# Three-attention transformer block on one core: stacks of 75 rows, the causal mask inside VectorE's maximum, and another opening

### What does this kernel compute?

```python
# first layer, per batch
scores = where(mask == 0, -1e9, q @ k.T / sqrt(8))
e = exp(scores - max(scores)) * mask
x = layer_norm((e / (sum(e) + 1e-9)) @ v @ Wo.T + bo + x) * ln_g + ln_b
# second layer, per batch
h = ln(x, ln1_g, ln1_b)
q, k, v = rope(h @ wq + bq) * 8 ** -0.5, rope(h @ wk + bk), h @ wv + bv
x = x + softmax(where(tril, q @ k.T, -inf)) @ v @ wo + bo
h = ln(x, ln2_g, ln2_b)
q, k, v = rope(h @ wq2 + bq2) * 8 ** -0.5, rope(ctx @ wk2 + bk2), ctx @ wv2 + bv2
x = x + softmax(q @ k.T) @ v @ wo2 + bo2
out = x + gelu(ln(x, ln3_g, ln3_b) @ fc1_w + fc1_b) @ fc2_w + fc2_b
```

### Which lines change?

It has six parts.

- The maximum's three rows move from 96, 104 and 112 to 72, 73 and 74. The matmuls for the maxima read 72 rows in place of 96, and those for the exponentials 75 in place of 128. The fills of the rows from 64 up, by ScalarE for queries and keys and by VectorE for the context's keys, are replaced by transfers of rows of ones.
- The first item has code of its own: keys come before queries, VectorE makes all of its splits, and six of the nine query copies are issued by ScalarE's queue. The first weights, inputs and vectors arrive in smaller pieces over two queues.
- TensorE runs 5 matmuls of 512 columns before the first weights are there, and 26 behind the first query matmul, that nothing reads.
- In the causal items the units of one head (query tiles 2 and 3, of 384 and 512 keys) lose the mask matmul. VectorE runs one fused instruction there, which adds a mask from SBUF, multiplies by -1 and takes the minimum.
- GpSimd adds the next bias only once VectorE's normalisation has read the rows.
- TAKES is another order of the steps.

```diff
--- before.py
+++ after.py
@@ -43,10 +43,11 @@
 PARTS_OF = ((0,), (1, 2))
+FIRST_Q_BY = {"act": ((0,), (1,)), "sp": ((), (2,))}
 BLOCKS = PARTS * PARTS
 STACK = BLOCKS * HD
-M_ROW = 96
-M_STEP = 8
+M_ROW = STACK
+WITH_M = M_ROW + PARTS
...
@@ -56,12 +57,13 @@
 NEVER = -3.0e38
-ONES_PAIR = float(np.array([0x3F803F80], np.uint32).view(np.float32)[0])
+LARGEST = float(np.finfo(np.float32).max)
 SCALE = float(np.float32(1.0) / np.sqrt(np.float32(HD)))
 (W_Q0, W_K0, W_V0, W_O0, W_Q1, W_K1, W_V1, W_O1, W_Q2, W_K2, W_V2, W_O2) = range(12)
-W_FIRST = W_V0 + 1
+W_FIRST, W_NEXT = W_K0 + 1, W_V0 + 1
+WARM_EARLY, WARM_LATE = 5, 26
 W_FC1, W_FC2, N_W = 12, 12 + NF, 12 + 2 * NF
...
@@ -120,12 +122,15 @@
     plain = n // B == LAYER0
+    if n == 0:
+        return [("kc0", 0, 0), ("q0", 0, 0), ("kc_parts", 0, 0), ("kc_parts", 0, 1), ("q_parts", 0, 0), ("q_parts", 0, 1),
+                ("masks", 0, 0)]
     out = [("q0" if plain else "q", n, 0), ("q_parts", n, 0), ("q_parts", n, 1)]
...
         out += [("kc0" if plain else "kc", n, 0), ("kc_parts", n, 0), ("kc_parts", n, 1)]
-    return out + ([("masks", 0, 0)] if n == 0 else [])
+    return out
...
@@ -182,14 +187,14 @@
 TAKES = (
-    "ppppppppMMpMMMppppMpMMMpMMMMMvvMMMpMApAMAAAMpMAMpMAAMMApAMAAMAMMMAMpAMMAAMMcpAccMAApcAcApAAMcMApMcAA"
...
+    "pppppppppppMMMpMMMMMMpMMMMMpvvMMpMMAMMpAMpMAApApMMAAAMMAMpAAAAMMMAMMAMpAMpAMcAcAAcpAMpMcvcpAAcAMMAcA"
...
@@ -257,7 +262,7 @@
         causal = sb("causal", [P, P], BF16)
-        causal_t = sb("causal_t", [P, P], BF16)
+        later = sb("later", [P, S])
         bias16 = sb("bias16", [P, T, SK], BF16)
...
@@ -384,69 +390,62 @@
-        def rest_words(stacked):
-            return stacked[REST_ROW:P].bitcast(F32)
+        def stack_parts(queue, dst, parts, of_query, split_to, count, done, which=range(PARTS)):
+            for part in which:
+                queue.wait_ge(split_to, (count - 1) * SPLIT + PART_AT[part])
+                for other in range(PARTS):
+                    c = part * PARTS + other if of_query else other * PARTS + part
+                    queue.dma_start(dst[c:STACK:BLOCKS], parts[:, part, :]).then_inc(done, 16)
...
         def _(sp):
-            def inputs(b):
-                sp.dma_start(x_tr[b][:], x_t[b]).then_inc(inputs_in[b], 16)
-                sp.dma_start(ctx_tr[b][:], ctx_t[b]).then_inc(inputs_in[b], 16)
             def residual(b):
...
             sp.dma_start(w[:, 0:W_FIRST], weights[:, 0:W_FIRST]).then_inc(first_in, 16)
-            inputs(0)
-            sp.dma_start(vec[:], vectors).then_inc(first_in, 16)
+            sp.dma_start(ctx_tr[0][:], ctx_t[0]).then_inc(ctx_in[0], 16)
+            sp.dma_start(vec[:], vectors).then_inc(vec_in, 16)
             sp.dma_start(mask_i, mask.rearrange("(t p) k -> p t k", p=P)).then_inc(masks_in, 16)
             sp.dma_start(mask_ti, mask_t).then_inc(masks_in, 16)
-            inputs(1)
-            inputs(2)
-            sp.dma_start(row[:], rows.partition_broadcast(P)).then_inc(rows_in, 16)
-            def stack_parts(dst, parts, of_query, split_to, count, done, which=range(PARTS)):
-                for part in which:
-                    sp.wait_ge(split_to, (count - 1) * SPLIT + PART_AT[part])
-                    for other in range(PARTS):
-                        c = part * PARTS + other if of_query else other * PARTS + part
-                        sp.dma_start(dst[c:STACK:BLOCKS], parts[:, part, :]).then_inc(done, 16)
-            sp.wait_ge(kc_set, Q_RING)
-            sp.wait_ge(qk_set, 1)
+            sp.dma_start(w[:, W_FIRST:W_NEXT], weights[:, W_FIRST:W_NEXT]).then_inc(first_in, 16)
+            for later in (1, 2):
+                sp.dma_start(ctx_tr[later][:], ctx_t[later]).then_inc(ctx_in[later], 16)
+            sp.wait_ge(ones_set, 1)
+            for ring in kc_st:
+                sp.dma_start(ring[M_ROW:WITH_M], ones_rows[:, 0:SK]).then_inc(kc_ones, 16)
...
                 a, b = n // B, n % B
-                if kind == "q_parts":
-                    if n < Q_RING:
-                        sp.wait_ge(qk_set, n + 1)
-                    elif k == 0:
+                if kind == "q_parts" and n == 0:
+                    stack_parts(sp, q_st[0], q16[0], True, q_split, 1, q_stacked[0], FIRST_Q_BY["sp"][k])
+                elif kind == "q_parts":
+                    if n >= Q_RING and k == 0:
                         sp.wait_ge(pv_done, pv_at(n - Q_RING + 1, 0))
-                    stack_parts(q_st[n % Q_RING], q16[n % RING], True, q_split, n + 1, q_stacked[n % Q_RING],
+                    stack_parts(sp, q_st[n % Q_RING], q16[n % RING], True, q_split, n + 1, q_stacked[n % Q_RING],
                                 PARTS_OF[k])
                     if (n, k) == (1, 1):
+                        for ring in k_st:
+                            sp.dma_start(ring[M_ROW:WITH_M], ones_rows[:]).then_inc(k_ones, 16)
                         for later in range(B):
...
-                    stack_parts(kc_st[n % Q_RING], kc16, False, kc_split, kc_splits(n), kc_stacked[n % Q_RING],
+                    stack_parts(sp, kc_st[n % Q_RING], kc16, False, kc_split, kc_splits(n), kc_stacked[n % Q_RING],
                                 PARTS_OF[k])
                 if kind == "k_stack":
-                    if k_fills(n) == 1:
-                        sp.wait_ge(qk_set, Q_RING + RING)
-                    else:
+                    if k_fills(n) > 1:
                         sp.wait_ge(pv_done, pv_at(n - RING + 1, 0))
-                    stack_parts(k_st[n % RING], k16, False, k_split, n - SELF * B + 1, k_stacked[n % RING])
+                    stack_parts(sp, k_st[n % RING], k16, False, k_split, n - SELF * B + 1, k_stacked[n % RING])
                 if kind == "turn_max":
                     sp.wait_ge(e_done, E_AT[at] + 1)
-                    sp.dma_start(q_st[n % Q_RING][M_ROW:M_ROW + PARTS * M_STEP:M_STEP], m_tr[n % RING][:]).then_inc(m_stacked[n % RING], 16)
+                    sp.dma_start(q_st[n % Q_RING][M_ROW:WITH_M], m_tr[n % RING][:]).then_inc(m_stacked[n % RING], 16)
                     if n == 0:
-                        sp.dma_start(w[:, W_FIRST:N_W], weights[:, W_FIRST:N_W]).then_inc(rest_in, 16)
-                        inputs(3)
+                        sp.dma_start(w[:, W_NEXT:N_W], weights[:, W_NEXT:N_W]).then_inc(rest_in, 16)
+                        sp.dma_start(x_tr[3][:], x_t[3]).then_inc(x_t_in[3], 16)
+                        sp.dma_start(ctx_tr[3][:], ctx_t[3]).then_inc(ctx_in[3], 16)
                         sp.dma_start(tab[:], rope).then_inc(tab_in, 16)
...
@@ -464,7 +463,7 @@
-            for m in (ident16, ident, causal, causal_t):
+            for m in (ident16, ident, causal, later):
                 settle(pool.memset(m[:], 0.0))
...
@@ -472,8 +471,9 @@
                                       fill=NEVER, base=0, channel_multiplier=1))
-            pool.affine_select(out=causal_t[:], in_=causal_t[:], pattern=[[1, P]], compare_op=ALU.is_ge,
-                               fill=NEVER, base=0, channel_multiplier=-1).then_inc(idents_set, 1)
+            diagonal = later[:, S - P:S]
+            pool.affine_select(out=diagonal, in_=diagonal, pattern=[[-1, P]], compare_op=ALU.is_ge, fill=NEVER,
+                               base=0, channel_multiplier=1).then_inc(idents_set, 1)
             pool.wait_ge(idents_set, 1)
...
@@ -512,23 +512,16 @@
+                    pool.wait_ge(hat_ready, n + 1)
                     add_row(b, res, NEXT_ROW[a])
...
         def _(act):
-            act.wait_ge(fill_set, 2)
-            to_fill = [(q, 0) for q in q_flat] + [(k, 1) for k in k_flat]
-            def fill_next():
-                stacked, value = to_fill.pop(0)
-                target = rest_words(stacked)
-                act.activation(target, fill[REST_ROW:P, value:value + 1].broadcast_to(list(target.shape)), ACT.Copy)\
-                    .then_inc(qk_set, 1)
-            later_fills = {("kc_parts", 0): 1, ("q_parts", 1): 3}
-            fill_next()
-            act.wait_ge(first_in, 32)
+            act.dma_start(x_tr[0][:], x_t[0]).then_inc(x_t_in[0], 16)
+            act.dma_start(row[:], rows.partition_broadcast(P)).then_inc(rows_in, 16)
+            for later in (1, 2):
+                act.dma_start(x_tr[later][:], x_t[later]).then_inc(x_t_in[later], 16)
+            act.wait_ge(vec_in, 16)
             for at, (kind, n, k) in enumerate(ORDER):
...
@@ -549,7 +542,10 @@
                     ins.then_inc(e_done, 1)
-                if kind.endswith("_parts"):
+                if kind == "q_parts" and n == 0:
+                    stack_parts(act, q_st[0], q16[0], True, q_split, 1, q_stacked[0], FIRST_Q_BY["act"][k])
+                elif kind.endswith("_parts") and n:
...
@@ -569,8 +565,6 @@
                         act.activation(parts[:, 1], rot[:, 0, 0:cols], ACT.Copy).then_inc(done, 1)
-                        for _ in range(later_fills.get((kind, n), 0)):
-                            fill_next()
```

(103 more changed lines are left out.)

### What does the profiler show before the change?

One profiled execution on the slowest core, in us unless ns is written; L12 is line 12 of the kernel. 1 busy time (PEld: TensorE's weight loads), 2 busy tenths in 40 slices (PEclk: granted clock), 3 DMA queues, 4 the chain that ended last, 5 costly groups with the idle time before them and its releaser, 6 DMA issues.

```text
span 415.2 us, 7643 instructions
## 1 busy us (share of the span) xinstructions
PE 355.9 (86%) x2800; PEld 188.7 (45%) x2800; DVE 264.6 (64%) x669; ACT 270.1 (65%) x379; POOL 167.1 (40%) x255
## 2 busy tenths in 40 slices
PE   4073999888798989997999799989798899999786
PEld 1042555444353634454445445544335456654454
DVE  3146467799899988873997278946336582822430
ACT  6792656585375368664776867668767896787242
POOL 6205012202237276744657565647655270200220
PEclk9995999999899999996999999999899999999689
DMA  6464723024013302111300321112103022000001
GB/s 199 124 174 115 291 60 96 18 77 142 17 38 93 99 7 75 40 58 62 115 3 0 96 89 52 19 59 64 21 2 121 16 89 51 27 5 26 2 1 50
DMA packets 36736, 27.94 MB, mean 67 GB/s; under 512 B 12495, under 2 KB 35727, under 8 KB 36444
## 3 DMA queue, kind: packets, MB, share of 16 engines
q1 hardware_dynamic: 36700, 27.47, 22.3%
HBM read 5.53 MB, written 1.05 MB: 16 GB/s over the span
## 4 chain that ended last, share of the span: by engine, by line
PE 58%; ACT 14%; DVE 14%; issue 5%; DMA 4%; POOL 3%; SPq 1%; ACTq 0%; DVEq 0%; POOLq 0%
PE ps_o L851 13%; PE ps_v L797 10%; PE ps_e L823 8%; DVE negm L682 5%; ACT e L584 4%; PE ps_v L884 4%; ACT rot L549 3%; PE ps_e L832 3%; PE ps_v L803 3%; PE ps_v L865 3%; PE ps_e L876 3%; PE ps_e L759 3%; DVE hat L644 2%; PE ps_e L829 2%; PE ps_e L830 2%
## 5 line engine op out<-in xcount | busy, mean ns | idle before, releaser
L584 ACT ACTIVATE e<-ps_e 77x1024 f32<-77x1024 f32 (+2 forms) x192 | 147.6, 807 | 69.3 <-PE ps_e L823 40.4
L682 DVE TENSOR_REDUCE negm<-ps_v 128x6 f32<-128x462 f32 (+5 forms) x272 | 154.4, 615 | 58.4 <-PE ps_v L797 39.2
L851 PE MATMUL ps_o<-e,v_st 77*32 77x512 f32 (+4 forms) x768 | 81.8, 502 | 2.9 <-DVE res L709 1.2
L509 POOL TENSOR_SCALAR_AFFINE_SELECT e<-e 128x256 f32<-128x256 f32 x128 | 51.2, 410 | 41.6 <-ACT e L584 39.7
L797 PE MATMUL ps_v<-k_flat,q_flat 96*128 96x512 bf16 (+3 forms) x256 | 61.5, 307 | 3.0 <-DVE negm L682 0.9
L823 PE MATMUL ps_e<-q_flat,k_flat 128*128 128x512 bf16 (+3 forms) x256 | 53.7, 308 | 4.4 <-DMA q_flat<-m_tr 2.2
L487 POOL TENSOR_TENSOR rstd<-var,minus_half 128x4 f32<-128x4 f32 x16 | 16.7, 1041 | 76.4 <-DVE var L638 76.1
L354 POOL TENSOR_TENSOR rot<-rot,tab 128x512 f32<-128x512 f32 (+1 forms) x28 | 27.6, 1008 | 45.0 <-ACT rot L549 45.0
L803 PE MATMUL ps_v<-causal,ident 128*128 128x128 bf16 (+2 forms) x176 | 43.5, 247 | 0.0
L797 PEld LDWEIGHTS ps_v<-k_flat,q_flat 96*128 96x128 bf16 x256 | 22.5, 99 | 31.5 <-DVE negm L682 17.9
L797 PEld LDWEIGHTS ps_v<-kc_flat,q_flat 96*128 96x128 bf16 x512 | 29.6, 102 | 15.1 <-issue 4.9
(11 more groups left out here) (105 smaller groups left out, 483.4 us busy)
## 6 DMA issues: line engine op xcount, KB each, us to landing
q_flat<-q SPq DMA_DIRECT2D x108, 128.0 KB
k_flat<-k SPq DMA_DIRECT2D x36, 128.0 KB
kc_flat<-kc SPq DMA_DIRECT2D x72, 19.2 KB
w<-in_weights SPq DMA_DIRECT2D x1, 1088.0 KB, 5.3
h_tr<-in_x_t SPq DMA_DIRECT2D x4, 256.0 KB, 3.2
resb<-in_x SPq DMA_DIRECT2D x4, 256.0 KB, 5.0
tab<-in_rope SPq DMA_DIRECT2D x1, 1024.0 KB, 7.7
out<-res SPq DMA_DIRECT2D x4, 256.0 KB, 2.3
```

What stands on the lines that cost most here:

```text
L509: pool.affine_select(out=both, in_=both, pattern=[[0, 2], [1, P]], compare_op=ALU.is_ge, fill=0.0, base=0, channel_multiplier=-1).then_inc ...
L584: act.activation(e[0:keys, place % 2, 2 * u:2 * u + 2, 0:cols], ps_e[0:keys, E_AT[at] % E_RING, :, 0:cols], ACT.Exp).then_inc(e_done, 1)
L682: dve.tensor_reduce(negm[n % RING][:, t, h:h + heads], src[:, 0:heads * keys].rearrange("p (h k) -> p h k", h=heads), AX_X, ALU.max, negat ...
L851: ins = pe.matmul(ps_o[32 * j:32 * j + 32, S - cols:S], v_st[n % RING][0:keys, at_v:at_v + 32], e[0:keys, place % 2, j, 0:cols], start=fir ...
```

### How fast was the old version?

| | before |
|---|---|
| median of 3 runs (lowest to highest) | 414.77 us (413.45 to 415.81) |
| profiled execution: time, span | 416.96 us, 415.2 us |
| TensorE matmul busy | 355.9 us (86%), 2800 instructions |
| TensorE weight loads busy | 188.7 us (45%) |
| VectorE busy | 264.6 us (64%), 669 instructions |
| ScalarE busy | 270.1 us (65%), 379 instructions |
| GpSimd busy | 167.1 us (40%), 255 instructions |
| mean granted TensorE clock | 0.958 |

### What was predicted before the run?

The first item's chain was taken to bound the time before 40 us, then TensorE, with VectorE nearly as busy in the causal item's maxima: 415 - 8 - 6 + 1 - 3 = 399 us, range 388 to 409.

### Did it help?

Slower: a run takes 3.0% more time than it did.

The changed kernel is slower: the ratio of its time to that of the kernel before is 1.030, with a 95% interval of 1.023 to 1.037. The four executions took 425.0, 429.4, 438.6 and 452.1 us (median 434.0), at mean granted TensorE clocks of 0.940, 0.936, 0.898 and 0.875; the kernel before took 413.5 to 415.8 us, median 414.95.

A forecast was written before the change was run, and what follows sets the result against it.

The forecast's parts named there:

- The part on rows: Matmuls for maxima and exponentials: reading 72 and 75 rows was to leave TensorE's time as it is; no term.
- the gains that were counted: Whole kernel: start -8 us, causal items' maxima -6 and +1 us, normalisation -3 us, taking 415 us to 399.
- the stacks: The 72-row and 75-row operands of the matmuls: same columns, so TensorE's time was to stay the same.
- The start: First item's opening: keys first and two queues take about 5 us off, dropped ScalarE fills some 3; -8 us.
- The maxima of the causal items: Causal items: 128 mask matmuls go, 13 us of TensorE, half on the path, -6 us; VectorE's fused passes +1 us.
- The rival named in the prediction: VectorE in causal items: fused pass costs twice a reduction, about 79 us more, 35 on the path, 433 us; slower 0.06.
- The normalisation: VectorE's 128-column pass, GpSimd's add held back: 433 to about 280 ns, 10 us over 64 passes, -3 us.
- The new order: Order of the steps across the kernel: counted as nothing.

### Why was the prediction wrong?

The prediction was 399 us, with a range of 388 to 409 and 0.90 for faster. The time is 3.0% longer than before (1.023 to 1.037), a median of 434.0 us against 414.95. Two things went wrong. The part on rows, counted as nothing, costs 2.1 of the 3.0 points. And the gains that were counted, 16 us in sum, did not come: the changed kernel with its part on rows undone is still at 1.009 of the time before, where the forecast was 0.96.

**The main cause of the longer time: matmuls that read 72 and 75 rows in place of 96 and 128 keep TensorE's clock low for longer.** The step that failed is the sentence that the stacks "leave the columns, and so TensorE's time, as they are". The columns are the same, but the clock isn't. In the changed kernel the granted clock falls at 107 us to 0.5 of full speed (1.2 GHz) and stays there for some 14 us in which TensorE is busy for 14.0 of 14.0 us, with matmuls of 72 and 75 rows in the majority; in the kernel before it falls at the same place and is back after some 3 us. The runs part this from all else. The changed kernel made to read 125 and 128 rows, with fills of zeros, took 421.1 to 423.3 us at 0.96; the changed kernel took 425.0 and 429.4 us at 0.94, and 438.6 and 452.1 us at 0.90 and 0.88. On the kernel before, three rows moved side by side gave 421.5 us with 96 and 128 rows read (clock 0.951 to 0.970), and 431.1 us with 72 and 75 (0.927 to 0.942). In their profiles the clock is at its low level for 25 us and for 63. From 130 to 136 us TensorE was equally busy in both (4.81 and 4.82 us) at full clock; then the clock of the narrow one fell, and it was busy for 12.93 us of a stretch of 13 at 0.51. The number of rows read does not settle the clock alone: the kernel before with only the fused maximum added, which reads 96 and 128 rows, was busy for 10.15 us of 10.24 at 0.50 as well. But in the profiles of six kernels with wide matmuls the clock is low for 25 to 39 us in all, and in those of the two with narrow ones for 63 and 89 (the latter in the execution of 438.6 us). All eight executions of the two narrow kernels have a mean clock of 0.942 or less; of the 57 of wide ones in these experiments, four have. Why fewer rows do this is not shown. The changed kernel's executions spread from 425.0 to 452.1 us, and the longer ones have the lower clock; what makes one execution worse than another is open.

The Trainium skill, "TensorE: Matmul & The Clock Gate", section "What's actually happening", says that the clock follows how busy TensorE has been recently. If busy is taken as busy time alone, the kernel before with 72 and 75 rows read disagrees: 12.93 of 13 us busy, and 0.51.

**The second cause: the maximum's three rows side by side.** The prediction gave this no term. The transfer of 48 KB lands 2.7 us after its issue with rows 96, 104 and 112, and 3.7 us with rows 72 to 74 or 125 to 127 (medians of the twelve transfers of an execution), and the scores for each item's exponentials need it. With rows 125 to 127 as the only difference the kernel before took 421.5 us, 1.018 of its time (1.009 to 1.028), some 7.7 us more. TensorE stood idle for these transfers for 7.9 us in place of 2.2, so most of the cost, 5.7 us, is the wait itself. In the changed kernel with wide matmuls, putting the rows apart again, with 96 rows read for the maxima in place of 125, brought the time from 421.9 to 416.7 us. The Trainium skill, "SBUF — State Buffer", section "Door 1: The DMA port swizzle", has rows 72 to 75 on one port, rows 124 to 127 on another, and 96, 104 and 112 on three, at about 27 GB/s each. By its figures an estimate is 48 KB / 27 GB/s = 1.8 us against 0.6 us, 1.2 us more; the medians show 1.05 us more, and roughly agree.

**The start, put at -8 us, gave 0.4 us at the first scores and about 1 us at the scores for the first exponentials.** The claim was that keys first and two queues take 5 us off, and the fills 3. The keys' copies are 19.2 KB each and the queries' 128 KB. Putting the small ones first moved the large ones from 8.39 us to 11.07 us, also because ScalarE now loaded its table (1.28 us) behind the first query matmul, and the last query copy became the one that the scores wait for (5.14 us of TensorE idle). Further on, the first maximum's rows were copied by ScalarE at 31.63 us against 38.47, but that is not the fills' doing: the new order alone on the kernel before, with all fills in place, has this copy at 31.19 us. SyncE's queue was busy from 27.74 us with nine key copies of a later item, so it sent the rows only at 36.93 us against 39.09, and with the slower transfer the scores for the exponentials started at 41.12 us against 41.97. The new order alone had them at 40.51. So at this point no gain is left for the new opening and the missing fills. They were not tried by themselves.

**The maxima of the causal items, put at -6 + 1 us, came out at no gain.** The fused maximum alone on the kernel before measured 1.002 (0.997 to 1.007). The term that was mis-sized is TensorE's gain and its share of the path: 13 us of its time were counted and half of that on the path; its busy time fell by 6.5 us, and none of it shows in the time. VectorE's side was nearly as small as counted. A fused unit is a pass of 719 ns and a reading of 142 ns for its result, but the reading overlaps the next pass: units of 512 columns start every 0.65 us, where the reductions start every 0.60 us, and VectorE's busy time grew by 4.5 us against the 1 us of the sum. Its share of the chain of waits grew from 14% to 25%. The Trainium skill, "VectorE: DVE Perf Modes", section "Two Vector instructions with no wait between them", says that an operation that writes out its accumulator is two instructions; the trace agrees, with its 142 ns. The rival named in the prediction, a fused pass of twice the price and 433 us, gives nearly the measured median by a mechanism that isn't there: the price is 0.65 us against 0.60, and the pass alone moves nothing.

**The normalisation, put at 433 to 280 ns, went to 354 ns.** Half of the step: the pass got shorter, by 79 ns. What that is worth in time wasn't tried by itself.

**The new order, put at nothing, costs 1.3% (1.006 to 1.020) on the kernel before.** That is about 5 us. The changed kernel with all of its part on rows undone, which keeps this order, the opening, the fused maximum and the later bias add, is at 1.009 (1.004 to 1.013). So all parts other than the rows together bring no gain, and the loss beyond them is the rows'.

Left open: why fewer rows keep the clock low, and whether the matmuls for the maxima or those for the exponentials do more of it; and what the order is worth inside the changed kernel. The warming matmuls were not tried apart.

### What carries over to other kernels?

Rows of a matmul that hold only zeros may not be free to drop: look at the granted clock of stretches in which TensorE is busy throughout, and try the narrow and the wide form on the chip before a layout is built around the narrow one. Where a few rows are sent on a path that TensorE waits for, try them in different parts of the partitions and read the landing time from the trace. When a transfer is to start earlier, read the issuing queue in order of time: what stands ahead of it there decides, and so do the sizes of what is put first. And price a pair of instructions by the distance from one start to the next where they run back to back: their durations can overlap. Before a gain at one point of the trace is put down to one part of a change, look at the same point in the run that has another part alone.

### What did the runs show of the hardware?

- TensorE can be busy for 12.93 of 13 us at a clock of 0.51. About the same steps with 96 and 128 rows read ran at 1.00, although TensorE was busy for only 8.65 and 8.95 of 10 us. A stretch of 10.15 of 10.24 us at 0.50 occurs with 96 and 128 rows too, but there is less low clock in all: 25 to 39 us of an execution against 63 and 89.
- Three rows of 16 KB took about 1 us longer to land when they lay side by side (3.7 us against 2.7).
- The fused add and minimum of 512 columns took 719 ns on VectorE and 142 ns more for its result; back to back, such pairs started every 0.65 us, because the reading overlaps the next pass, and reductions of 684 ns every 0.60 us.
